# Joining the two mixing products of a Fourier layer on the chip instead of after a trip through DRAM

### What does this kernel compute?

```python
x_ft = jnp.fft.rfft2(x, axes=(-2, -1))                       # x normalised per image and channel
top = jnp.einsum('bixy,ioxy->boxy', x_ft[:, :, :M1, :M2], w1)    # complex, M1 = M2 = 32
bot = jnp.einsum('bixy,ioxy->boxy', x_ft[:, :, -M1:, :M2], w2)
out_ft = out_ft.at[:, :, :M1, :M2].set(top)
out_ft = out_ft.at[:, :, -M1:, :M2].set(bot)
...
x = x + L0(gn(x))      # L0 = irfft2(out_ft)
x = x + L1(gn(x))      # 1x1 and depthwise convolutions, 8x8 patch FFT product, norm, gate, projection
```

### Which lines change?

For each half chunk ScalarE copies the imaginary-weight product to `by_im` and the real-weight product to `ys`. TensorE multiplies `by_im` by a constant 128x128 matrix `rotate`, which exchanges real and imaginary rows and sets the sign; VectorE adds the result from PSUM into `ys`. Only the joined product is stored: `spectra` has half the bytes, and each image is one load of 512 KB in place of four of 256 KB. `Y_im`, the sign column and the join after the load are gone. The mixing uses six PSUM banks in three pairs, and two banks take the rotated parts. The table work of TensorE after the mixing waits for the joined products in place of the copies. The order of rows of `spectra` and of the table `eh` changes alike.

```diff
-                sp.wait_ge(y_joined, 2 * i)
-            for r in range(2):
-                for part, dst in enumerate((Y, Y_im)):
-                    sp.dma_start(dst[64 * r:64 * r + 64, :, :],
-                                 spectra[:, :, :, (r + part) % 2, i, :, :, part].rearrange("j q k h v e -> (j q k) (h v) e")
-                                 ).then_inc(y_in, 16)
+            sp.dma_start(Y[:, :, :], spectra[:, :, :, i].rearrange("j q m e -> (j q m) e")).then_inc(y_in, 16)
...
-            eng.wait_ge(y_act, 2 * n + 2)
-            eng.wait_ge(y_dve, 2 * n + 2)
+            eng.wait_ge(joined, 2 * n + 2)
...
-            pe.wait_ge(y_joined, 2 * i + 1)
+            pe.wait_ge(y_in, 16 * (i + 1))
...
             for half in range(2):
+                if 2 * n + half >= MIX_PAIRS:
+                    pe.wait_ge(re_made, 2 * n + half - MIX_PAIRS + 1)
...
                 last.then_inc(mixed, 1)
+                if half == 1:
+                    pe_rotate(n, 0)
+                elif n > 0:
+                    pe_rotate(n - 1, 1)
+
+        def pe_rotate(n, half):
+            pe = nc.tensor
+            m = 2 * n + half
+            pe.wait_ge(im_made, m + 1)
+            if m >= 2:
+                pe.wait_ge(joined, m - 1)
+            for qp in range(2):
+                last = nc.tensor.matmul(rotated_part(n, half, qp), rotate_sb[:, :],
+                                        by_im[qp][half][:, :, :].rearrange("p k e -> p (k e)"), start=True, stop=True)
+            last.then_inc(rotated, 1)
...
-            pe.wait_ge(y_act, 2 * CHUNKS)
-            pe.wait_ge(y_dve, 2 * CHUNKS)
+            pe_rotate(CHUNKS - 1, 1)
+            pe.wait_ge(joined, 2 * CHUNKS)
             pe_taps(range(EARLY_T // 2))
             pe_warm(WARM["spectra"], 0)
             pe_taps(range(EARLY_T // 2, EARLY_T))
...
+        def act_im(act, n):
+            for half in range(2):
+                act.wait_ge(mixed, 2 * n + half + 1)
+                for qp in range(2):
+                    last = nc.scalar.copy(by_im[qp][half][:, :, :], mix_parts(n, half, qp)[:, :, 1])
+                last.then_inc(im_made, 1)
+                for qp in range(2):
+                    last = nc.scalar.copy(re_rows(n, half, qp), mix_parts(n, half, qp)[:, :, 0].rearrange(
+                        "p k (q c) -> p q k c", q=2))
+                last.then_inc(re_made, 1)
...
-        def dve_join(dve, i):
-            settle(dve)
-            dve.wait_ge(y_in, 64 * (i + 1))
-            for a, z in ((0, 8), (8, C)):
-                nc.vector.scalar_tensor_tensor(Y[:, :, a:z], Y_im[:, :, a:z], sign_sb[:, :], Y[:, :, a:z],
-                                               ALU.mult, ALU.add).then_inc(y_joined, 1)
+        def dve_join(dve, n, half):
+            dve.wait_ge(rotated, 2 * n + half + 1)
+            dve.wait_ge(re_made, 2 * n + half + 1)
+            for qp in range(2):
+                o = re_rows(n, half, qp)
+                last = nc.vector.tensor_tensor(o, o, rotated_part(n, half, qp).rearrange(
+                    "p (k q c) -> p q k c", q=2, c=C), ALU.add)
+            last.then_inc(joined, 1)
...
             dve_taps(dve, T_DVE)
-            dve_join(dve, 0)
...
             dve_normal(dve, 0, 0, 1)
-            dve_join(dve, 1)
             dve_normal(dve, 0, 0, 0)
```

More of the change, by code:

```diff
@@ L40 @@
 NPART = 2
+MIX_PAIRS = 3
 BANK = 512
@@ L107 @@
 MIX = 4 * 2 * B
+PIX_MIX = K8 // 2 * 2 * C
 XQ = 4
@@ L122 @@
 T_ACT = [f for f in range(T_FILLS) if f not in T_DVE]
-TABLES = [int(n) for n in np.cumsum([0, 4 * HL * HQ // 2, 2 * W, 2 * PP, P, PP, P, 1])]
+TABLES = [int(n) for n in np.cumsum([0, 4 * HL * HQ // 2, 2 * W, 2 * PP, P, PP, P])]
 SMALL_W = [int(n) for n in np.cumsum([0, C16, C16, 2 * P, 1])]
@@ L157, in dft_constants @@
     eh = np.zeros((2, NKY, 2, 2, HL, HQ // 2))
-    order = np.arange(NKY).reshape(2, 4, 2, 2, 2).transpose(0, 4, 1, 2, 3).ravel()
+    order = np.arange(NKY).reshape(2, 4, M1 // 4).transpose(0, 2, 1).ravel()
     for s2 in range(2):
@@ L208, in dft_constants @@
     pair = np.kron(np.ones((2, 1)), np.eye(PP))
-    by_im = np.where(np.arange(P) < P // 2, -1.0, 1.0)[:, None]
+    rotate = np.kron(np.eye(P // (2 * B)), np.kron([[0, 1], [-1, 0]], np.eye(B)))
     f32 = np.float32
@@ L213, in dft_constants @@
         "fh": fh.astype(f32), "gw": gw.reshape(W, 2 * 2 * KX).astype(f32),
-        "tables": np.concatenate([eh[:, order].reshape(P, -1), cw.reshape(P, 2 * W),
-                                  inv2.reshape(P, 2 * PP), avg4, pair, fold, by_im], 1).astype(f32),
+        "tables": np.concatenate([eh[:, order].swapaxes(0, 1).reshape(P, -1), cw.reshape(P, 2 * W),
+                                  inv2.reshape(P, 2 * PP), avg4, pair, fold], 1).astype(f32),
+        "rotate": rotate.astype(f32),
         "basis": basis.astype(np.float16), "tapscale": tapscale.astype(f32),
@@ L221, in build @@
 def build(nc, x, x_by_row, mix_w, w1x1, taps_qk, toep_v, small_w,
-          fh, gw, tables, basis, tapscale, ident, out):
-    spectra = nc.dram_tensor("spectra", [2, 2, 4, 2, B, 2, 2, NPART, KX * C], F32).ap()
+          fh, gw, tables, rotate, basis, tapscale, ident, out):
+    spectra = nc.dram_tensor("spectra", [2, M1 // 4, 2 * 4, B, KX * C], F32).ap()
     rows_dram = nc.dram_tensor("rows_dram", [P, 4 * BANK], F32).ap()
@@ L237, in build @@
         tables_sb = sb(ctx, "tables_sb", [P, TABLES[-1]])
-        eh_sb, cw_sb, inv_sb, avg4_sb, pair_sb, fold_sb, sign_sb = (tables_sb[:, a:z] for a, z in zip(TABLES, TABLES[1:]))
+        eh_sb, cw_sb, inv_sb, avg4_sb, pair_sb, fold_sb = (tables_sb[:, a:z] for a, z in zip(TABLES, TABLES[1:]))
         small_w_sb = sb(ctx, "small_w_sb", [P, SMALL_W[-1]])
@@ L247, in build @@
         early = ExitStack()
[L248 to L251, removed]
         Wm = [sb(early, f"Wm{n}", [P, 2, 2, GRP, K8 // 2, QH, C]) for n in range(CHUNKS - 1)]
@@ L271, in build @@
         st1 = sb(early, "st1", [P, 8])
-        sb(early, "gap1", [P, 496])
+        rotate_sb = sb(early, "rotate_sb", [P, P])
+        sb(early, "gap1", [P, 496 - P])
         first = ExitStack()
@@ L275, in build @@
         first.close()
-        ys = [sb(early, f"ys{n}", [P, 2, NPART, 2, K8, C]) for n in range(2)]
+        ys = [sb(early, f"ys{n}", [P, 2, 2, K8, C]) for n in range(CHUNKS)]
         def sb_basis(stack, n):
@@ L292, in build @@
         after_mix.close()
-        ys += [sb(early, f"ys{n}", [P, 2, NPART, 2, K8, C]) for n in range(2, CHUNKS)]
+        sb(early, "gap2", [P, 3 * 4 * 2 * P])
+        by_im = [[sb(early, f"by_im{qp}{half}", [P, K8 // 2, 2 * C]) for half in range(2)] for qp in range(2)]
         XS = sb(early, "XS", [P, M1 // 4, 2, KX, 2, B])
@@ L354, in build @@
         bd_zero = sem("bd_zero"); bd_act = sem("bd_act"); bd_dve = sem("bd_dve")
-        mixed = sem("mixed"); y_act = sem("y_act"); y_dve = sem("y_dve")
-        y_out = sem("y_out"); y_out_pool = sem("y_out_pool"); y_joined = sem("y_joined")
+        mixed = sem("mixed")
+        im_made = sem("im_made"); re_made = sem("re_made"); joined = sem("joined"); rotated = sem("rotated")
+        y_out = sem("y_out"); y_out_pool = sem("y_out_pool")
         basis_in = [sem(f"basis_in{n}") for n in range(4)]
@@ L413, in mix_bank, with rotated_part, mix_parts @@
         def mix_bank(n, half, qp):
-            return bank[4 * (n % 2) + 2 * half + qp]
+            return bank[2 * ((2 * n + half) % MIX_PAIRS) + qp]
+        def rotated_part(n, half, qp):
+            return bank[2 * MIX_PAIRS + half][:, qp * PIX_MIX:(qp + 1) * PIX_MIX]
+        def mix_parts(n, half, qp):
+            return mix_bank(n, half, qp)[:, :].rearrange("p (k r e) -> p k r e", k=K8 // 2, r=NPART)
         def settle(eng):
@@ L523, in store_spectra @@
                     at = 32 * g + MIX * q
-                    eng.dma_start(spectra[j, q, :, :, :, hf, :, :, g * K8 * C:(g + 1) * K8 * C
-                                          ].rearrange("k r b v p e -> (k r b) (v p) e"),
-                                  ys[n][at:at + MIX, :, :, q].rearrange("p v r k c -> p (v r) (k c)")).then_inc(stored, 16)
+                    eng.dma_start(spectra[j, hf * QH + q:(hf + 1) * QH:2, :, :, g * K8 * C:(g + 1) * K8 * C].rearrange(
+                        "q m b e -> (m b) q e"), ys[n][at:at + MIX, :, q].rearrange("p u k c -> p u (k c)")
+                        ).then_inc(stored, 16)
         @block.sync
@@ L557, in _ @@
             sp_spectra(sp, 0)
-            sp.wait_ge(y_in, 64)
+            sp.wait_ge(y_in, 16)
             sp_x(sp, 0, 0)
@@ L679, in pe_stage1 @@
                 last.then_inc(s1_row_dft, 1)
-            pe.wait_ge(second_in, 16 * 2)
+            pe.wait_ge(second_in, 16 * 3)
             for half in range(2):
@@ L714, in pe_rows @@
             for f in range(4):
-                if f == 1:
-                    pe.wait_ge(y_joined, 2 * i + 2)
                 for o in range(8):
@@ L941, in pe_mix @@
             pe.wait_ge(bd_dve, BD_DVE[0] + BD_DVE[1] * n)
-            if n >= 2:
```

(20 more changed lines are left out.)

### What does the profiler show before the change?

One profiled execution on the slowest core, in us unless ns is written; L12 is line 12 of the kernel. 1 busy time (PEld: TensorE's weight loads), 2 busy tenths in 40 slices (PEclk: granted clock), 3 DMA queues, 4 the chain that ended last, 5 costly groups with the idle time before them and its releaser, 6 DMA issues.

```text
span 375.8 us, 8886 instructions; the slowest of 8 cores (369.9 to 375.8 us)
## 1 busy us (share of the span) xinstructions
PE 304.0 (81%) x3878; PEld 220.4 (59%) x3878; DVE 169.9 (45%) x280; ACT 174.7 (46%) x307; POOL 45.7 (12%) x46
## 2 busy tenths in 40 slices
PE   1989864486579594999959999976699999998894
PEld 2866764386567493665655546544576567654563
DVE  2863322221125643212444366878451258275933
ACT  1573522111327753455744345862536677524531
POOL 4000011110001640000000002515004000002400
PEclk9988867658758576588976999999959999999998
DMA  7999999987899769044960610017965550400026
GB/s 181 280 347 337 338 334 330 270 247 183 188 226 278 150 118 216 36 111 113 203 136 16 171 41 0 3 28 143 186 185 127 124 118 18 112 2 0 3 56 168
DMA packets 29335, 57.51 MB, mean 153 GB/s; under 512 B 4200, under 2 KB 19304, under 8 KB 26216
## 3 DMA queue, kind: packets, MB, share of 16 engines
q1 hardware_dynamic: 28752, 56.29, 57.4%
q0 software_dynamic: 256, 0.52, 0.5%
q10 hardware_dynamic: 288, 0.13, 0.2%
HBM read 34.52 MB, written 7.34 MB: 111 GB/s over the span
## 4 chain that ended last, share of the span: by engine, by line
PE 53%; DMA 20%; SPq 8%; DVE 7%; ACT 5%; issue 5%; POOL 1%; DVEq 0%; ACTq 0%; POOLq 0%
PE bank L781 23%; DMA Wm<-in_mix_w 8%; DMA Y_im<-spectra 6%; PE bank L771 5%; SPq L452 5%; PE bank L677 5%; PE bank L836 3%; DMA xs<-xl 3%; PE bank L873 3%; PE bank L690 2%; PE bank L740 2%; PE bank L845 2%; PE bank L719 2%; DMA xt<-in_x_by_row 2%; POOL xl L594 1%
## 5 line engine op out<-in xcount | busy, mean ns | idle before, releaser
L781 PE MATMUL bank<-xk,T 128*64 128x256 f32 x768 | 100.8, 418 | 2.5 <-ACT xk L1107 1.7
L781 PEld LDWEIGHTS bank<-xk,T 128*64 128x64 f32 x768 | 57.8, 145 | 46.0 <-issue 14.3
L1144 ACT ACTIVATE qks<-bank 64x512 f32<-64x512 f32 x64 | 37.9, 592 | 37.8 <-PE bank L781 37.5
L771 PE MATMUL bank<-w,xs 96*128 96x48 f16 x1088 | 37.5, 195 | 15.0 <-DMA xs<-xl 9.6
L1420 DVE TENSOR_TENSOR qks<-qks 128x512 f32<-128x512 f32 x32 | 20.5, 688 | 57.3 <-DMA qks<-qks 57.3
L771 PEld LDWEIGHTS bank<-w,xs 96*128 96x128 f16 x1088 | 35.4, 104 | 18.6 <-DMA xs<-xl 10.2
L1412 DVE COPY xk<-bank 128x480 f32<-128x480 f32 (+1 forms) x52 | 30.8, 624 | 31.3 <-PE bank L771 29.6
L1107 ACT ACTIVATE xk<-bank 128x480 f32<-128x480 f32 x60 | 32.6, 572 | 22.7 <-PE bank L771 22.2
L951 PE MATMUL bank<-Wm,bd 128*32 128x128 f32 x512 | 22.3, 348 | 14.6 <-issue 8.7
L615 POOL TENSOR_TENSOR o_sb<-o_sb,tmp 128x1024 f32<-128x1024 f32 x5 | 14.6, 2952 | 151.5 <-DVE tmp L1497 151.5
L951 PEld LDWEIGHTS bank<-Wm,bd 128*32 128x32 f32 x512 | 20.1, 142 | 16.4 <-issue 16.2
(11 more groups left out here) (103 smaller groups left out, 352.4 us busy)
## 6 DMA issues: line engine op xcount, KB each, us to landing
Wm<-in_mix_w SPq DMA_DIRECT2D x16, 1024.0 KB, 27.8
xt<-in_x_by_row SPq DMA_DIRECT2D x8, 512.0 KB, 11.8
x1n<-in_x SPq DMA_DIRECT2D x8, 512.0 KB, 9.0
qks<-qks SPq DMA_DIRECT2D x64, 64.0 KB, 2.0
qks<-qks SPq DMA_DIRECT2D x32, 128.0 KB, 2.3
out_y<-x1c SPq DMA_DIRECT2D x32, 128.0 KB, 2.3
xs<-xh SPq DMA_DIRECT2D x12, 272.0 KB, 6.1
basis<-in_basis SPq DMA_DIRECT2D x4, 784.0 KB
```

The lines of the kernel that those rows point to most:

```text
L771: last = nc.tensor.matmul(bank[PW_BANK[r % 4]][:, k * GC:(k + 1) * GC], xs[:, p, PS * rb:PS * rb + WR, :].rearrange("k r c -> k (r c)"), w ...
L781: last = nc.tensor.matmul(bank[to][64 * e:64 * e + 64, i * NP:(i + 1) * NP], T[:, g * GC + ch, t, :], xk[:, ch, :, t:t + PB].rearrange("p ...
L1144: last = nc.scalar.activation(dst[e][u % RING][64 * e:64 * e + 64], bank[4 + ty][64 * e:64 * e + 64, :], ACT.Copy)
```

### How long did it take before?

| quantity | value |
|---|---|
| median of 3 runs | 378.58 us (377.77 to 378.87) |
| the profiled execution: its time | 377.58 us |
| the profiled execution: span of the slowest core | 375.8 us |
| spans of the 8 cores | 369.9 to 375.8 us |
| mean granted TensorE clock of the 8 cores | 0.841 to 0.890 |
| TensorE busy | 304.0 us (81%) |
| VectorE / ScalarE / GpSimd busy | 169.9 / 174.7 / 45.7 us |
| on the chain that ended last: TensorE / DMA / DMA issue | 53% / 20% / 8% |
| read from / written to DRAM | 34.52 / 7.34 MB |

### Faster or slower?

Change in run time: -2.7%.

The changed kernel takes 368.56 us (median; 366.63 to 371.85) against 378.73 us for the kernel before: ratio 0.9725, 95% interval 0.9687 to 0.9764. Timed again later, beside the kernel before on one chip, it takes 367.92 against 376.06 us, ratio 0.9774 (0.9738 to 0.9810). The forecast of 374.5 us and its range of 371.0 to 378.0 were too high.

The account below looks back on a forecast made before the run. TensorE was to bound the first row transform, and GpSimd's share of `xl` the `xs` loads, with DMA queues following. Sum: 378.6 - 0.7 - 3.4 = 374.5 us, between 371.0 and 378.0; faster 0.80, within 0.3% 0.10, slower 0.10.

Parts of the forecast that it names:

- both places: Last mixing matmul to first row transform, 0.7 us counted; and the first image's normalisation before `xl`, 3.4 us.
- the 2 to 3.5 us of the forecast: After the last mixing matmul: a copy, up to four rotations and a sum make the last product ready that much later.
- TensorE itself becomes the limit: Before the first row transform: table work and constant matmuls wait for the joined product, ending at 92.8 to 94.3 us.
- The second place: First image's normalisation: removing VectorE's wait and join starts the `xs` loads 2.7 to 4.5 us earlier; 3.4 taken.
- the 3.58 and 5.38 us that the forecast allowed: Length of GpSimd's share of `xl`, the next limit: 3.58 us beside the join, 5.38 us on the second image.

### Why was the prediction wrong?

The direction and both places were right; the size was not. Forecast were 4.1 us; measured were 10.2 us at first and 8.1 us when both kernels were timed again. By stages, as means over the cores of one execution each, the gain is 10.5 us. The way from the last mixing matmul to the first row transform gave 2.5 us, where the forecast counted 0.7. The row transform gave 3.5 us, where it counted nothing. The ways from the norm to `xl` and on to the first filters gave 2.7 us, where it counted 3.4. The stretch behind gave 1.9 us, where it counted nothing.

**The main cause of the gain is that the spectra travel in half the bytes, above all in the load.** With the joined product loaded as four pieces of 256 KB again, and nothing else changed, the row transform started 17.8 us behind the last mixing matmul instead of 13.8. These 4.0 us are the largest step that one run put back. The load of `x` is issued only when the spectra have landed, and in the changed kernel the first addition of `x` waits for that load on every core, so the landing moves both. In the kernel before, that addition waited for TensorE:

```profile
109.61 0.69 DVE L1345 SCALAR_TENSOR_TENSOR x1n<-bank,x1n 128x512 f32<-128x512 f32 x1 [14.58 <-PE bank L740]
```

In the mean it stood 32.4 us behind the last mixing matmul before the change and 27.2 us after it, and 31.5 us with the four loads put back.

What the load is worth in the time is known only roughly. With the four loads the ratio to the kernel before rose from 0.973 to 0.977 up to 0.989, 4.5 to 6.4 us (0.012 to 0.017 of 378.5 us), but the ratios come from different chips. On its own chip that kernel was 0.7 us slower than the changed kernel with TensorE's stop moved back (below), with intervals that overlap; with the 1.0 to 1.8 us which that stop cost on another chip, this makes 1.7 to 2.5 us. So the load is the largest cause by the traces; that it is the largest in the time is not shown.

Against the lighter transfers stands the joining itself: the product was ready 3.15 us behind the last mixing matmul in the mean, 0.75 us before the change, so 2.4 us later, within the 2 to 3.5 us of the forecast. (It took a rotation for one matmul record of 0.45 us; each is two, eight of them in 3.2 us on the profiled core.) From there to the issue of the first load, with the store between, it took 6.05 us instead of 7.13; no run put the store's bytes back. From that issue to the last landing it took 4.50 us instead of 7.75, and from the landing to the row transform, where the join had stood, 0.13 instead of 0.72. The net of this place is 2.5 us, from 16.4 to 13.8.

**The step that failed first: "TensorE itself becomes the limit", with 0.7 us counted.** The forecast let the table work and the constant matmuls behind the joined product take as long as before, so that they end at 92.8 to 94.3 us, 13.5 to 15.0 us behind the last mixing matmul, and hold the row transform back. They ended at 91.54 us, 13.3 us behind it, on the profiled core, and 11.6 us behind it in the mean. On the profiled core the row transform then waited 0.4 us for the load; on the other seven it waited 1.8 to 3.2 us. So the load stayed the limit. Two things made room. TensorE had been idle for 3.5 us ahead of the row transform on the slowest core of the kernel before, from which the forecast was read, but for 5.4 us in the mean. And the work itself became faster: from the ready product to its end it took 8.4 us in the mean instead of 10.2. These rows give, for stretches of one core, PE busy, PEld, DVE, ACT and POOL busy, then the granted clock, the DMA share and GB/s; first the changed kernel:

```profile
75.00:78.20 3.20, 3.20 (x65) 2.82 (x56) 0.00 (x0) 0.00 (x0) 0.00 (x0) 0.50 0.87 210
78.20:81.50 3.30, 3.20 (x12) 2.28 (x8) 0.81 (x3) 1.20 (x4) 0.00 (x0) 0.61 0.69 191
82.20:84.60 2.40, 2.35 (x66) 2.35 (x67) 0.73 (x2) 1.16 (x2) 1.00 (x2) 0.81 0.31 77
```

and the kernel before:

```profile
75.70:79.40 3.70, 3.64 (x64) 3.19 (x64) 0.00 (x0) 0.00 (x0) 0.00 (x0) 0.50 0.89 257
79.40:80.10 0.70, 0.00 (x0) 0.00 (x0) 0.69 (x1) 0.59 (x1) 0.00 (x0) 0.50 1.01 337
80.10:83.80 3.70, 3.60 (x65) 3.63 (x66) 0.69 (x1) 1.20 (x2) 1.02 (x2) 0.51 0.87 245
```

On this core of the kernel before, the first table group ran at a granted clock of 0.51, near the lower level of 1.2 GHz, and took 3.57 us. In the changed kernel the rotations stand in the gap, the clock is 0.81 in that group, and it takes 2.27 us, 1.3 us less. In the mean of the cores the group took 3.08 us before and 2.10 us after. In the six profiled executions that have the rotations, all 48 cores ran this group at 0.81 or more; in the five without them, 22 of 40 ran it at 0.50 to 0.52. No run took the rotations out alone.

**A term that was not in the sum: TensorE's stop for its own program.** The forecast left the idle time of 5.1 us inside the row transform alone, as if it belonged to the transform. It does not: with the load of `x`, and what is issued behind it, held back until the transform was done, the stop vanished on all eight cores, from 5.65 to 0.00 us. A 16 KB packet of the queue that the profile calls "instruction" was moved 1.4 to 1.7 us before TensorE went on, on every core, and with the load held it came 5 to 6 us sooner after the start of the transform. And its place is a place in the program: 34 matmul records added far ahead moved it from 201 to 167 of 256 records in the kernel before, and 94 added to the changed kernel moved it from 167 to 201. The Trainium skill, "Runtime: NRT & Kernel Launch", section "Instruction fetch mechanics", says that a queue of the engine's own fetches blocks of 256 instructions while the block before runs. The trace agrees with the size, if a record is a weight load and a matmul: 34 and 94 make 128 records, and on one core of the changed kernel two later stops, in a 1x1 convolution, stand 128 records apart:

```profile
179.97 4.89 PE L775 MATMUL bank<-w,xs 96*128 96x48 f16 x128 [1.85 <-issue]
186.71 0.56 PE L775 MATMUL bank<-w,xs 96*128 96x48 f16 x10 [1.85 <-issue]
```

The section also calls the cost mostly hidden; here it was 5.65 us, and the measurement decides. The change shortened the stop to 2.35 us. Putting it back cost 2.8 us between the row transform and the norm, and on one chip 1.0 us of the time by the medians, 1.8 us by the ratios, with intervals that overlap. So it is a part of the gain, and a smaller one than the 3.3 us by which it shrank, since the load of `x` is the next wait. A theory that this stop and a like one in a later 1x1 convolution, which the change shortened too, together held 5 us, half of the gain, fell with that run.

**The second place was right in kind; its row was not typical.** The forecast took 3.4 us for removing the join in front of `xl`. On the slowest core of the kernel before, from which it was read, the way from the norm to `xl` was 12.8 us; after the change it is 9.6 us, with GpSimd's share ending last as forecast, after 4.67 us, between the 3.58 and 5.38 us that the forecast allowed. But that core had the longest wait, 3.25 us against 0.1 to 2.3 us on the other seven, and alone had a join of 3.38 us, against 1.4 us. In the mean of the cores the way was 11.2 us, so it fell by 1.7 us. The join moved behind `xl` in the kernel before gave 2.4 us of time, and the join put back into the changed kernel cost 2.1 us. VectorE's share slowed down too, which the forecast left out: it took 5.52 us beside GpSimd's and 3.40 us behind it. It still ended 0.26 us ahead of GpSimd's on the profiled core, so this cost nothing. Rows of the kernel before, the first image's join and VectorE's share, neither of them beside GpSimd's share:

```profile
93.61 1.42 DVE L1336 SCALAR_TENSOR_TENSOR Y<-Y_im,tables_sb,Y 128x256 f32<-128x256 f32 x2 [2.11 <-DMA Y_im<-spectra]
...
130.76 3.40 DVE L1402 TENSOR_TENSOR xl<-x1n,xh 128x160 f16<-128x160 f32 x3
```

The Trainium skill, "SBUF — State Buffer", section "SBUF: two separate sides", says that the two engines share a pair of ports, which a GpSimd instruction, or a VectorE one that reads two inputs from SBUF or runs in a two-port mode, holds for its whole length. The longer times agree with it in kind: the join took 3.38 us beside GpSimd's share, and with the join put back into the changed kernel the normalisation beside it took 3.35 us instead of 1.30.

**What stays open.** From the first filters to the end the profiled run of before takes 219.6 us and that of after 217.8, at a mean granted clock of 0.93 in both. Four variants of the kernel before take 216.6 to 218.1 us there, so these 1.9 us are not laid to the change. Why the moved stop shrank only to 4.2 us in the kernel before, and to 2.4 us at the same place of the changed kernel, stays open; the load of `x` begins 0.7 us ahead of the row transform in the one and 0.1 us ahead of it in the other, on all cores, which may bear on it.

### What carries over to other kernels?

An idle time that the profile lays to "issue" in the midst of a run of like matmuls can be the engine waiting for its program behind large loads: look at whether it stands at the same record on every core, and count it as a wait of its own, which a change of the program's length can move. When a change both delays a result and lightens its transfer, price both from rows, and ask what the engines do in the new gap: what runs behind a filled gap may run at a higher clock. Take waits and idle time from all cores, not from the slowest one, and expect a wait that is removed to uncover the next: here the load of `x`. And compare two variants on one chip before their difference is called a price.

### What did the runs show of the hardware?

At one place of the program TensorE's stop for its program was 5.1 to 6.3 us long when 2 MB of loads were issued beside it, and 0.00 us with these loads held back. With 3.2 us of rotations between the mixing and the table work, in place of a gap, the granted clock of the first table group was 0.81 instead of 0.51 on the profiled cores. VectorE's share of `xl` took 3.40 us behind GpSimd's and 5.52 us beside it, and its join 1.42 us alone and 3.38 us beside GpSimd's share; GpSimd's share took 3.58 us beside the join and 4.67 us beside VectorE's share.
